# Two conditioned linear-attention layers on one core: each group of later loads moves one sequence later in the SyncE queue

## The chip, the cores and the metric

The kernel runs on one core of a Trainium2 chip. The metric is the device time of one execution in microseconds (us), taken as the median of several executions. Before the change it is 294.15 us (two runs, 293.57 and 294.74).

## The reference, cut to what matters

Sixteen sequences of 256 rows and 256 features pass through two layers of the same form, with other weights and another number of heads (8, then 16):

```python
xn = layernorm(x)                              # per row of 256 features
q, k, v = xn @ Wq + bq, xn @ Wk + bk, xn @ Wv + bv     # k and v masked
q = softmax(q per head); k = softmax(k over the sequence)
att = k^T v per head                           # small: 32x32 or 16x16
y = q att
scale, shift = split(silu(emb) @ W_emb + b_emb)    # one pair of rows per sequence
h = layernorm(y) * (1 + scale) + shift
x = x + silu(h) @ W_out + b_out
```

`emb` is the same for both layers, so scale and shift of both can be worked out at any time before they are used. They need `W_emb`, 512 by 512 numbers in float32, 1 MB for each layer.

## The kernel before, in words

An item is one sequence in one layer. There are 32 of them, 0 to 15 in layer 0 and 16 to 31 in layer 1, and each passes through a pipeline in which the engines work on different items at once. No planner decides at run time: each engine has its own list of steps, written out by hand, and takes them strictly in that order. Between engines only semaphores keep order.

What an item goes through, with the names used below. x is read into the tile `x_all`; VectorE takes its statistics (`x_statistics`, L898); z is the normalised row, split into two float16 parts, z_hi (ScalarE, L365) and z_lo (VectorE, L930). SyncE then has the DMA engines turn both parts (`turn_z_high`, L269, and `turn_z_low`, L277). TensorE multiplies the turned z by the weights: `project_k` (L1435) and `project_qv` (L1455, once for each half t of the rows). VectorE takes the mask row in `k_shift` (L943), ScalarE takes exponentials, TensorE turns them (L1469, L1499), forms the attention (L1527) and the output (L1541), and after a second normalisation projects out (L1488).

For each layer there is also work that is done once. `weight_rows` (L1370 to L1375) and `k_weights`, `qv_weights` on VectorE fold the first normalisation into the weights, from the tile `w_raw`. `film_products` (L1385) multiplies the condition by `wemb`, the tile of `W_emb`; VectorE copies the product out (`film_rows_out`, L862), `film_turned` (L1393) turns it and `film_columns` makes the columns that `condition` uses later.

SyncE (SP in the rows) issues nearly all DMAs, and all of them through one queue. It first issues the loads that the start needs (x of sequences 2 and 3, the weights of layer 0, and so on; ScalarE issues x of sequences 0 and 1), and then goes through a loop over s. In step s it issues the two turns of item s, the mask row of item s (from item 2 on), and then `later_loads(s)`, which for s from 0 to 7 loads what is needed later:

- s = 0: `w_raw` and `row_b` of layer 1 (768 KB and 384 KB)
- s = 1: x of sequences 4 and 5 (512 KB) and `wemb` of layer 0 (1 MB)
- s = 2: `wemb` of layer 1 (1 MB) and `wo_raw` of layer 0 (256 KB)
- s = 3, 4: x of sequences 6 to 8 and of 9 to 11 (768 KB each)
- s = 5, 6: x of 12 and 13 and of 14 and 15 (512 KB each)
- s = 7: `wo_raw` of layer 1 (256 KB)

What sets the order around the change: a turn waits until its z part is there (`z_hi_ready`, `z_lo_ready`) and until TensorE has finished `project_k` and both `project_qv` of the item two before, whose buffer it takes over (`turned_z_free`, L258 to L262). The mask row waits for `k_shift` of the item two before. A load waits for nothing of its own, so it is issued as soon as the steps ahead of it in the loop are.

Who waits for the loads: TensorE's list begins (L1545 on) with warm-up products, the projections of items 0 and 1, `attend(item(0))`, and then `film_products(0)`, which waits for `wemb` of layer 0, `project_k(item(2))`, `weight_rows(1)` and, later, `film_products(1)` just ahead of `project_k(item(3))`. VectorE's list has `x_statistics(item(4))`, which waits for x of 4 and 5, just ahead of `film_rows_out(0)`; and `x_statistics(item(6))`, which waits for x of 6 to 8, ahead of `q_shift(item(3))` and `k_shift(item(4))`.

Of the kernel before, what the change touches and what calls it, by code (L numbers as in the profile page):

```python
# [38 lines left out]
def two_layers(nc, x, cond_t, mask0_row, mask1_row, mask0_col, mask1_col, identity, indicators,  # L39
# [22 lines left out]
    with ctx:  # L62
# [121 lines left out]
        def item(index):  # L184
            return Item(index, B, L)
# [7 lines left out]
        def sequence_of(a):  # L193
            return x_all[:, a.sequence * N:a.sequence * N + N]


        @block.sync
        def _(sp):
            def load(tile, source, sem):
                sp.dma_start(tile, source).then_inc(sem, 16)  # L200

            def load_chunked(tile, source, chunks, sem):
                load(tile[:, :].rearrange("p (c n) -> p c n", c=chunks), source.rearrange("(c p) n -> p c n", p=P), sem)

            def load_sequences(first, n):
                load(x_all[:, first * N:(first + n) * N].rearrange("p (a t f) -> p a t f", a=n, t=T),
                     x_dram[:, first:first + n], x_in[first])

            load(col[:, :], columns, col_in)
            load_chunked(w_raw[0], w_in[0], C, w_in_s[0])  # L210
            load(row_b[0][:, :], rows[0].partition_broadcast(P), rows_in[0])
            load(cond[:, :], cond_t, cond_in)
            for i in range(2):
                load(m_row[i][:, :], mask0_row[i].partition_broadcast(P), m_row_in[i])
            load(m0c[:, :], mask0_col, vmask_in)
            load(m1c[:, :], mask1_col, vmask_in)
            for b in range(2, 4):
                load_sequences(b, 1)

            def mask_rows_to_dram():  # L220

                sp.wait_ge(mask_rows_made, L)
                for l in range(L):
                    sp.dma_start(mask_dram[l], m_add[l][:, :]).then_inc(mask_rows_out, 16)

            def later_loads(s):

                if s == 0:
                    load_chunked(w_raw[1], w_in[1], C, w_in_s[1])
                    load(row_b[1][:, :], rows[1].partition_broadcast(P), rows_in[1])  # L230
                if s == 1:
                    load_sequences(4, 2)
                    load_chunked(wemb[0], w_emb[0], EC, wemb_in[0])
                if s == 2:
                    load_chunked(wemb[1], w_emb[1], EC, wemb_in[1])
                    load_chunked(wo_raw[0], w_out[0], C, wo_in[0])
                if s == 3:
                    load_sequences(6, 3)
                if s == 4:
                    load_sequences(9, 3)  # L240
                if s == 5:
                    load_sequences(12, 2)
                if s == 6:
                    load_sequences(14, 2)
                if s == 7:
                    load_chunked(wo_raw[1], w_out[1], C, wo_in[1])

            def mask_row(a):

                j, p = a.index, a.parity  # L250
                if not a.first_two:
                    if j == 2:
                        sp.wait_ge(mask_rows_out, 16 * L)
                    sp.wait_ge(k_neg_ready, j - 1)
                    sp.dma_start(m_row[p][:, :], mask_dram[a.layer, a.sequence].partition_broadcast(P))\
                      .then_inc(m_row_in[p], 16)

            def turned_z_free(a):  # L258
                if not a.first_two:
                    sp.wait_ge(k_done, a.index - 1)  # L260
                    for t in range(T):
                        sp.wait_ge(qv_done[t], a.index - 1)  # L262

            def turn_z_high(a):

                j, p = a.index, a.parity
                sp.wait_ge(z_hi_ready, j + 1)
                turned_z_free(a)
                sp.dma_start_transpose(zt_hi[p][:, :].rearrange("p (m r) -> p m r", r=P), z_hi[p][:, :])\  # L269
                  .then_inc(zt_hi_in[p], 16)  # L270

            def turn_z_low(a):

                j, p = a.index, a.parity
                sp.wait_ge(z_lo_ready, j + 1)
                turned_z_free(a)
                sp.dma_start_transpose(zt_lo[p][:, :].rearrange("p (m r) -> p m r", r=P), z_lo[p][:, :])\  # L277
                  .then_inc(zt_lo_in[p], 16)

            def store(a):  # L280

                if a.layer == L - 1:
                    sp.wait_ge(x_new, a.index + 1)
                    sp.dma_start(out_dram[:, a.sequence:a.sequence + 1],
                                 sequence_of(a).rearrange("p (a t f) -> p a t f", a=1, t=T)).then_inc(out_out, 16)

            mask_rows_to_dram()

            for s in range(0, 44):

                if s < 32:
                    turn_z_high(item(s))
                if s < 32:
                    turn_z_low(item(s))
                if s < 32:
                    mask_row(item(s))
                    later_loads(s)
                if s >= 12:
                    store(item(s - 12))

            sp.wait_ge(out_out, 16 * B)
# [443 lines left out]
        def _(dve):  # L745
# [279 lines left out]
            def y_sums(a):  # L1025

                _, sums, r = y_views(a)
                if not a.first_two:

                    dve.wait_ge(y_n_ready, a.index - 1)  # L1030
                dve.wait_ge(y_done, a.index + 1)
                vec.reciprocal(r, sums).then_inc(y_rsum_ready, 1)

            def y_divide(a):

                j, p, l = a.index, a.parity, a.layer
                y, _, r = y_views(a)
                dve.wait_ge(y_rsum_ready, j + 1)
                if not a.first_two:

                    dve.wait_ge(y_bn, j - 1)
                    for t in range(T):
                        dve.wait_ge(y_z_ready[t], j - 1)
                vec.tensor_tensor(y_n[p][:, :].rearrange("p (t h d) -> p t h d", t=T, d=DH[l]), y,
                                  r.unsqueeze(3).to_broadcast([P, T, HEADS[l], DH[l]]), ALU.mult).then_inc(y_n_ready, 1)
# [730 lines left out]
```

## Time and profile before

| | |
|---|---|
| median of the runs | 294.15 us (293.57 to 294.74) |
| the profiled execution | 294.96 us, of which the span (first to last instruction) is 293.1 us |
| TensorE (PE) | busy 281.0 us, 96% of the span |
| VectorE (DVE) | busy 267.2 us, 91% |
| ScalarE (ACT) | busy 242.9 us, 83% |
| GpSimd (POOL) | busy 167.0 us, 57% |
| mean granted TensorE clock | 0.993 of full speed |
| bytes moved by DMA | 26.78 MB, mean 91 GB/s |

Each instruction of the profiled execution has a start, counted in us from the start of the span, and a duration. PE is the matrix product itself, PEld the loading of its stationary operand. SPq is SyncE's queue: there, a row is the issue of a DMA, not its movement of data; the time from the start of the issue to the landing of the data is listed apart. The chain of waits is the chain of work that ended last, followed back from the last instruction; "issue" in it is time in which the engine waited for nothing that the profile shows. The granted clock is 1.00 at full speed, 2.4 GHz, and about half of that where it has fallen to 1.2 GHz.

### The profile page before, as it was taken

What the parts mean: (1) busy time and instruction counts of PE and PEld (TensorE: products, weight loads), DVE (VectorE), ACT (ScalarE), POOL (GpSimd) and SP (SyncE); (2) the same over time, 40 slices, a digit from 0 to 9 for tenths busy, and PEclk for the clock granted to TensorE, in tenths of its full rate; (3) what the DMA queues carried; (4) which work ended last, traced back from release to release, by engine and by line L of the source; (5) the groups of instructions that cost most, each with busy time, mean ns of one, the idle gap of its engine ahead of it and who ended that gap; (6) DMA issues with size and microseconds to landing.
All of it is one profiled execution on the core that took longest, in us unless ns stands there. A gap on an engine that the chain in (4) does not pass through costs nothing.

```text
span 293.1 us, 9245 instructions
## 1 busy us (share of the span) xinstructions
PE 281.0 (96%) x2919; PEld 205.7 (70%) x2919; DVE 267.2 (91%) x835; ACT 242.9 (83%) x557; POOL 167.0 (57%) x332
## 2 busy tenths in 40 slices
PE   7988999999999999999999999999999999999863
PEld 3444766777777777777777777777777777788642
DVE  3796989999999999999999999999999998899964
ACT  2334657999998888889999999999999999898840
POOL 2223302657686667666666666656666663358972
PEclk9999999999999999999999999999999999999979
DMA  7599696683222222223223231222223333311213
GB/s 247 152 250 267 190 160 177 123 136 85 69 45 49 57 54 57 55 57 46 51 53 37 57 55 39 56 55 57 55 58 43 94 83 94 128 36 59 87 62 121
DMA packets 51489, 26.78 MB, mean 91 GB/s; under 512 B 36656, under 2 KB 49648, under 8 KB 51440
## 3 DMA queue, kind: packets, MB, share of 16 engines
q1 hardware_dynamic: 50544, 25.55, 36.7%
q10 hardware_dynamic: 896, 0.63, 0.7%
q8 instruction: 24, 0.39, 0.6%
q14 instruction: 25, 0.20, 0.3%
HBM read 13.55 MB, written 4.23 MB: 61 GB/s over the span
## 4 chain that ended last, share of the span: by engine, by line
PE 85%; DVE 5%; POOL 4%; issue 3%; DMA 2%; ACT 1%; ACTq 0%; POOLq 0%; DVEq 0%
PE ps_qv L1455 28%; PE ps_k L1435 14%; PE ps_eo L1488 12%; PE ps_y L1541 9%; PE ps_qy L1499 6%; PE ps_eo L1469 4%; PE ps_att L1527 4%; PE ps_qy L1510 4%; DMA x_all<-in_x 2%; DVE g_lo L1086 1%; POOL y_rstd L654 1%; DVE w_raw L806 1%; PE ps_y L1385 1%; PE ps_y L1375 1%; PE ps_y L1393 1%
## 5 line engine op out<-in xcount | busy, mean ns | idle before, releaser
L1455 PE MATMUL ps_qv<-w_hi,zt_hi 128*128 128x512 f16 x128 | 48.5, 379 | 1.5 <-DVE w_lo L839 1.0
L1455 PE MATMUL ps_qv<-w_lo,zt_hi 128*128 128x512 f16 x128 | 48.5, 379 | 0.0
L1455 PE MATMUL ps_qv<-w_hi,zt_lo 128*128 128x512 f16 x128 | 48.5, 379 | 0.0
L677 POOL TENSOR_TENSOR x_plus<-x_all,row_b 128x512 f32<-128x512 f32 x32 | 41.5, 1298 | 10.7 <-DVE x_all L1094 10.5
L634 POOL TENSOR_SCALAR x_ve<-x_mv 128x2 f32<-128x2 f32 x32 | 16.2, 506 | 52.7 <-DVE x_mv L909 52.5
L408 ACT ACTIVATE v<-ps_qv,item_col 128x256 f32<-128x256 f32 x64 | 29.1, 466 | 11.2 <-PE ps_qv L1455 8.3
L1488 PE MATMUL ps_eo<-wo_hi,g_hi 128*128 128x256 f16 x120 | 33.3, 277 | 3.2 <-DVE x_all L1094 1.8
L1435 PE MATMUL ps_k<-zt_hi,w_hi 128*128 128x256 f16 x128 | 34.9, 273 | 0.2 <-issue 0.2
L1435 PE MATMUL ps_k<-zt_hi,w_lo 128*128 128x256 f16 x128 | 34.9, 273 | 0.0
L1435 PE MATMUL ps_k<-zt_lo,w_hi 128*128 128x256 f16 x128 | 34.9, 273 | 0.0
L1541 PE MATMUL ps_y<-att_e,eq_t 128*128 128x132 f32 (+1 forms) x256 | 34.5, 278 | 0.0
L376 ACT ACTIVATE ek<-k_neg,k_neg_max 128x256 f32<-128x256 f32 x64 | 31.6, 497 | 2.0 <-DVE k_neg_max L943 2.0
L1488 PE MATMUL ps_eo<-wo_lo,g_hi 128*128 128x256 f16 x120 | 33.3, 277 | 0.0
L1488 PE MATMUL ps_eo<-wo_hi,g_lo 128*128 128x256 f16 x120 | 33.3, 277 | 0.0
L450 ACT ACTIVATE h<-ps_qy,item_col 128x256 f32<-128x256 f32 x64 | 32.5, 562 | 0.8 <-PE ps_qy L1510 0.8
L637 POOL TENSOR_TENSOR x_rstd<-x_ve,neg_half 128x2 f32<-128x2 f32 x32 | 30.7, 961 | 2.7
L1541 PEld LDWEIGHTS ps_y<-att_e,eq_t 128*128 128x128 f32 x256 | 31.6, 190 | 0.5
L651 POOL TENSOR_SCALAR y_ve<-y_mv 128x2 f32<-128x2 f32 x32 | 7.2, 226 | 41.8 <-DVE y_mv L1066 41.5
L898 DVE BATCH_NORM_STATS2 x_stats<-x_all 128x6 f32<-128x256 f32 x64 | 23.7, 411 | 3.7 <-DMA x_all<-in_x 3.7
L1094 DVE SCALAR_TENSOR_TENSOR x_all<-ps_eo,x_plus 128x512 f32<-128x512 f32 x30 | 20.6, 687 | 5.9 <-PE ps_eo L1488 5.9
L1086 DVE SCALAR_TENSOR_TENSOR g_lo<-g,g_hi 128x512 f16<-128x512 f32 x32 | 23.5, 735 | 2.3 <-ACT g_hi L472 2.3
L365 ACT ACTIVATE z_hi<-z 128x512 f16<-128x512 f32 x32 | 20.2, 630 | 5.9 <-DVE z L920 3.6
(104 smaller groups left out, 772.2 us busy)
## 6 DMA issues: line engine op xcount, KB each, us to landing
out<-x_all SPq DMA_DIRECT2D x16, 256.0 KB, 2.4
m_row<-mask_rows SPq DMA_DIRECT2D x30, 128.0 KB, 3.2
wemb<-in_w_emb SPq DMA_DIRECT2D x2, 1024.0 KB, 7.1
w_raw<-in_w_in SPq DMA_DIRECT2D x2, 768.0 KB, 5.3
x_all<-in_x SPq DMA_DIRECT2D x3, 512.0 KB, 5.0
x_all<-in_x SPq DMA_DIRECT2D x2, 768.0 KB, 6.9
row_b<-in_rows SPq DMA_DIRECT2D x2, 384.0 KB, 5.9
x_all<-in_x ACTq DMA_DIRECT2D x2, 256.0 KB, 4.8
```

The source lines that it names most:

```text
L376: last = nc.scalar.activation(part(ek[p], c), part(k_neg[p], c), ACT.Exp, scale=-1.0, bias=k_neg_max[p][:, c:c + 1], accum_out=k_sum[p][:, ...
L408: nc.scalar.activation(part(v[p], t), ps_qv[:, t * BANK + D:(t + 1) * BANK], ACT.Copy, scale=item_col[a.layer][:, m:m + 1]).then_inc(v_rea ...
L450: last = nc.scalar.activation(part(h[p], c), part(ps_qy, c), ACT.Identity, scale=item_col[a.layer][:, ab + 2 * c:ab + 2 * c + 1], bias=ite ...
L637: pool.tensor_tensor(x_rstd[p][:, :], x_ve[p][:, :], neg_half[:, :], ALU.pow).then_inc(x_powered, 1)
L677: pool.tensor_tensor(x_plus[p][:, :].rearrange("p (t f) -> p t f", t=T), sequence_of(a).rearrange("p (t f) -> p t f", t=T), row_b[a.layer] ...
L898: last = vec.bn_stats(x_stats[p][:, 6 * t:6 * t + 6], part(sequence_of(a), t))
L1086: vec.scalar_tensor_tensor(g_lo[p][:, :], g[p][:, :], G_SCALE, g_hi[p][:, :], ALU.mult, ALU.subtract)\
L1094: vec.scalar_tensor_tensor(sequence_of(a), out_bank(a)[:, :], 1.0 / OUT_SCALE, x_plus[p][:, :], ALU.mult, ALU.add).then_inc(x_new, 1)
L1435: last = mm(part(ps_k, d).rearrange("p (t s) -> p t s", t=T), w[l][:, c * W + d * P:c * W + (d + 1) * P], zz[p][:, :].rearrange("p (t c s) ...
L1455: last = mm(part(ps_qv, t, BANK), zz[p][:, (t * C + c) * P:(t * C + c + 1) * P], w[l][:, c * W + D:(c + 1) * W], start=(n == 0), stop=(n = ...
L1488: last = mm(part(out_bank(a), t), gg[p][:, c * S + t * P:c * S + (t + 1) * P], part(w[l], c), start=(n == 0), stop=(n == 3 * C - 1))
L1541: last = mm(ps_y[:, t * BANK + c * E:t * BANK + (c + 1) * E], eq_t[p][:, c * S + t * P:c * S + (t + 1) * P], part(att_e[l][p], c, E), star ...
```

## The change

`later_loads(s)` leaves the end of step s. Step s now issues, after its two turns and ahead of its mask row, the loads that step s - 1 issued before. All loads keep their order among each other, their sizes, their places in memory and their semaphores.

```diff
@@ -293,8 +293,9 @@
                 if s < 32:
                     turn_z_low(item(s))
                 if s < 32:
+                    if s > 0:
+                        later_loads(s - 1)
                     mask_row(item(s))
-                    later_loads(s)
                 if s >= 12:
                     store(item(s - 12))
```

In SyncE's queue, with t0h and t0l for the two turns of item 0, m2 for the mask row of item 2 and L0 for `later_loads(0)`:

```
before:  t0h t0l L0 | t1h t1l L1 | t2h t2l m2 L2 | t3h t3l m3 L3 | t4h t4l m4 L4
after:   t0h t0l | t1h t1l L0 | t2h t2l L1 m2 | t3h t3l L2 m3 | t4h t4l L3 m4
```

## Rows read from the trace of the kernel before

**Rows 1.** The page, busy time of the engines, and the chain of waits by engine.
```profile
PE 281.0 (96%) x2919; PEld 205.7 (70%) x2919; DVE 267.2 (91%) x835; ACT 242.9 (83%) x557; POOL 167.0 (57%) x332
...
PE 85%; DVE 5%; POOL 4%; issue 3%; DMA 2%; ACT 1%; ACTq 0%; POOLq 0%; DVEq 0%
```

**Rows 2.** Timeline of SyncE's queue, 14 to 60 us: start, duration, what is issued.
```profile
18.21 0.58 SPq L200 DMA_DIRECT2D x_all<-in_x  x1
18.84 0.51 SPq L200 DMA_DIRECT2D wemb<-in_w_emb  x1
...
24.36 1.19 SPq L277 DMA_TRANSPOSE zt_lo<-z_lo  x1
25.66 0.52 SPq L255 DMA_DIRECT2D m_row<-mask_rows  x1
26.22 0.43 SPq L200 DMA_DIRECT2D wemb<-in_w_emb  x1
...
32.63 1.19 SPq L277 DMA_TRANSPOSE zt_lo<-z_lo  x1
```

**Rows 3.** Chain of waits in order of time, 0 to 70 us: start, duration, what.
```profile
28.22 0.94 PE ps_y L1385 x8
29.16 0.19 issue
29.35 1.47 PE ps_k L1435 x12
...
39.10 0.99 PE ps_y L1385 x8
...
49.43 0.10 issue
```

**Rows 4.** DMA issues in short windows: size, us from issue to landing (last number).
```profile
x_all<-in_x SPq DMA_DIRECT2D x1, 512.0 KB, 4.9
...
wemb<-in_w_emb SPq DMA_DIRECT2D x1, 1024.0 KB, 7.9
...
wemb<-in_w_emb SPq DMA_DIRECT2D x1, 1024.0 KB, 6.4
...
w_raw<-in_w_in SPq DMA_DIRECT2D x1, 768.0 KB, 5.2
...
x_all<-in_x SPq DMA_DIRECT2D x1, 768.0 KB, 7.7
...
x_all<-in_x ACTq DMA_DIRECT2D x1, 256.0 KB, 2.9
```

**Rows 5.** Timeline of VectorE, 0 to 60 us; in brackets the idle time before.
```profile
26.23 0.74 DVE L898 BATCH_NORM_STATS2 x_stats<-x_all 128x6 f32<-128x256 f32 x2
29.21 0.69 DVE L862 COPY film_rows<-ps_y 128x512 f32<-128x512 f32 x1 [2.24 <-PE ps_y L1385]
...
31.93 0.67 DVE L930 TENSOR_TENSOR z_lo<-z,z_hi 128x512 f16<-128x512 f32 x1
...
39.11 0.69 DVE L930 TENSOR_TENSOR z_lo<-z,z_hi 128x512 f16<-128x512 f32 x1
...
46.69 0.73 DVE L898 BATCH_NORM_STATS2 x_stats<-x_all 128x6 f32<-128x256 f32 x2
```

**Rows 6.** Timeline of TensorE, 279 to 286 us.
```profile
282.74 0.39 PE L1488 MATMUL ps_eo<-wo_hi,g_hi 128*128 128x256 f16 x1 [1.70 <-DVE x_all L1094]
...
285.71 0.31 PE L1488 MATMUL ps_k<-wo_hi,g_lo 128*128 128x256 f16 x1
285.86 0.27 PE L1488 MATMUL ps_k<-wo_hi,g_hi 128*128 128x256 f16 x1
```

**Rows 7.** Windows, 284 to 286 us: engines, then granted clock, DMA share, GB/s.
```profile
284.00:286.00 2.00, 2.00 (x12) 1.44 (x11) 1.44 (x2) 0.15 (x1) 2.00 (x2) 0.56 0.58 195
```

**Rows 8.** Timeline of TensorE, the warm-up products at the start.
```profile
1.44 5.16 PE L1362 MATMUL ps_k<-warm 128*128 128x512 f16 x13 [1.44 <-DVE warm L751]
...
9.77 7.50 PE L1362 MATMUL ps_k<-warm 128*128 128x512 f16 x34
```

**Rows 9.** Windows, 30 to 32 us, columns as in the group of windows above.
```profile
30.00:32.00 2.00, 2.00 (x17) 1.83 (x15) 2.00 (x11) 1.41 (x5) 0.52 (x2) 1.00 1.06 390
```

## The prediction

> **What bounds the kernel now.** I read the busy times first. TensorE is busy for 281.0 of 293.1 us, and the chain of waits is TensorE for 85% of it [rows 1]. So a microsecond of new idle time on TensorE ahead of its last items is a microsecond of the result; there is almost no idle time in which to win it back. Next I read SyncE's queue around the moved loads [rows 2]. The reader is to see that it is not the issue of a load that costs, but when it may start: a load starts as soon as the turn ahead of it in the list has gone out, and the turn of z_lo goes out only when VectorE has made that z_lo. Before the change `wemb` of layer 0 goes out at 18.84, behind the turns of item 1. Then I read who uses it, in the chain by time [rows 3]: TensorE multiplies by `wemb` at 28.22, 9.4 us after that issue and with no wait in front. `wemb` took 7.9 us to land [rows 4], so it was there at 26.7, 1.5 us ahead of its use. That 1.5 us is all the slack there is; the load is about to move by 7.4 us.
>
> **The change part by part.**
>
> *Turns of item 1 ahead of `w_raw` of layer 1.* The turns leave a queue with nothing large in front and land sooner. This gains nothing: TensorE reaches `project_k` of item 1 straight from earlier products, so no wait for them stands in the chain. `w_raw` itself goes out behind the second turn, at 18.2, in the place that x of 4 and 5 had; its 5.2 us [rows 4] end at 23.4, and `weight_rows(1)` stands on TensorE behind `project_k` of item 2, which ends at 30.8 [rows 3]. Hidden: 0.
>
> *x of 4 and 5, and `wemb` of layer 0.* These now go out behind the turns of item 2. The second of those is issued at 24.36 and takes 1.19 us [rows 2]; nothing in front of it changes, so x goes out at 25.7 (the place of the mask row now) and `wemb` 0.6 us later, at 26.3. When does `wemb` land? The nearest rows are its own 7.9 us, behind the same x load but with a queue that still had other weights in it, and the 6.4 us of `wemb` of layer 1, behind only a mask row [rows 4]. They give 34.2 and 32.7. Neither is nearer than the other (the x load stands in front, but the queue is emptier), so I take the middle, 33.4. TensorE, which would multiply at 28.22, waits 5.2 us; the ends are 4.5 and 6.0. VectorE too waits, at `x_statistics` of item 4 (26.23 now), until x lands at about 25.7 + 4.9 = 30.6. That wait costs nothing more: the next step there, `film_rows_out(0)`, already waits for TensorE's product [rows 5], and now does so until 34.4. **+5.2.**
>
> *What stands behind that wait.* On TensorE everything: `project_k` of item 2, `weight_rows(1)`, and all later items. On VectorE the film copy, the maxima of q, z_lo of item 3. Nothing can overtake. One small wait goes: the 0.19 us in front of `project_k` of item 2, which is the arrival of its turned z_lo [rows 3]; with 5 us more that has long landed. **-0.2.**
>
> *TensorE's clock.* The trace shows what a pause does near the end. After pauses of 1.11 and 1.70 us with four small turns between, the first product of the next burst starts at 282.74; from there 14 products go by until 285.71, one per 0.21 us, where the next ones follow at about 0.11 (the granted clock in that stretch is 0.56, the 1.2 GHz level) [rows 6, 7]. So 2.97 us of work held 1.5 us worth: a loss of 1.4 us. The new pause is longer than those two together, so I expect the same fall and charge 1.4. The ends: 0, if the clock stays up; and 2.3, from the start of the kernel, where 13 warm-up products took 5.16 us and 34 later ones 7.50, so that those 13 at the later pace would have needed 2.9 [rows 8]. **+1.4.**
>
> *`wemb` of layer 1.* It now goes out behind the turns of item 3. From `film_products(0)` to z_lo of item 3 VectorE's work is unchanged, so that turn goes out 32.63 - 28.22 = 4.4 us after `film_products(0)` starts, is issued in 1.2, and the load takes 5.2 (768 KB behind a turn) to 6.4 us: 10.8 to 12.0, and up to 0.9 more if the film products themselves run at the lower clock. TensorE comes to its use 39.10 - 28.22 = 10.9 us after, less 0.2, plus the 1.4 of the clock: 12.1. So a wait of 0 to 0.8 us here, at most 2.3 with 7.9 us of landing.
>
> *x of 6 to 8.* It now goes out behind the turns of item 4. From the end of z_lo of item 4 (39.80) to `x_statistics` of item 6 (46.69) are 6.9 us [rows 5]. The turn takes 1.2, the load 5.2 to 7.7 us for 768 KB [rows 4]: 6.4 to 8.9, a wait of VectorE of 0 to 2.0. It would reach TensorE in full, since `project_qv` of item 4 at 49.5 stands behind `q_shift` of item 3 and waits 0.10 us there already [rows 3]. A wait at `film_products(1)` gives this load as much slack, so the two don't add. I take **+0.3** for both, near the low ends, because the queue is emptier than in the 7.7 us row.
>
> *Mask rows.* Each of items 2 to 8 is now issued behind a group of loads, about half a microsecond later per load on SyncE, and lands behind them. The one of item 2 lands just after `wemb`, but `k_shift` of item 2 stands on VectorE behind the film rows made from that `wemb` and behind z_lo of item 3, 2.7 us of work further on [rows 5]. The one of item 4 lands behind x of 6 to 8, and `k_shift` of item 4 stands behind `x_statistics` of item 6, which waits for that load anyway. Cover for the others is the rest of their item's VectorE work. Cost 0; without cover, a few tenths each.
>
> *The remaining loads* (x from 9 on, `wo_raw`) are used many items later: 0. The two turns of each item keep their places relative to the big loads, one item shifted: 0.
>
> **Sum:** 5.2 - 0.2 + 1.4 + 0.3 = +6.7 us. The profiled execution took 294.96 us, 0.3% above the median of the runs, 294.15; the added time does not scale with that, so I put it on the median: 300.9, rounded to **301.0**. About 2% is what a measurement of this kernel can tell from no change, so 300.0 is the line for slower.
>
> **The rivals.**
>
> *A, the queue drains faster.* With little in front, the 1.57 MB of x and `wemb` could go at the 390 GB/s of the fastest stretch [rows 9], 4.0 us, after a start of 2.2 (256 KB of x took 2.9 us at the very beginning, less 0.7 at that rate [rows 4]): landed at 31.9, a wait of 3.7. Sum 3.7 - 0.2 + 1.4 + 0.3 = 5.2, time 299.4. Against it: 768 KB took 5.2 us behind one turn, more than 2.2 + 2.0. Chance 0.16. The Trainium skill, "DMA: Bandwidth & Descriptors", section on the anatomy of one DMA, fits a transfer on the GpSimd path as about 2.0 us plus the bytes at 436 GB/s; carried over as an estimate, the landing would be at 31.3 and the sum 4.5. By that fit `w_raw` would have needed 3.8 us, where its row has 5.2, so the trace speaks against it.
>
> *B, the clock stays up.* 6.7 - 1.4, and some 0.2 more at `film_products(1)`, which then comes sooner: +5.5, time 299.7. Against it: the shorter pauses near the end did bring the clock down. Chance 0.13.
>
> *C, the second waits bite.* `film_products(1)` and `x_statistics` of item 6 cost together 3 us instead of 0.3, by the long landings: 303.6. For it: the 7.7 us row; against it: less traffic around. Chance 0.17.
>
> *D, not slower.* The wait at `film_products(0)` doesn't arise, because `wemb` lands by 28.2. That decides at 1.9 us after its issue; the shortest load of x, a quarter of the size, took 2.9. The price is then only the 0.2 gained: 294 to 295. That `wemb` could go out before z_lo of item 2 is made is excluded by the list. Chance 0.04; a real gain 0.02 within it.
>
> **How the numbers follow.** My forecast has 0.50; its own range, from a wait of 4.5 to 6.0 and a clock loss of 0.7 to 2.3, is 299.6 to 302.6. A tenth of it and nearly all of A and B lie under 300.0, C lies above. Slower: 0.45 + 0.17 + 0.03 = 0.65; within 2%: 0.33; faster: 0.02. The range reaches below A and B and above C, 298.4 to 304.2; D and a C with a fully cold clock are left out.
>
> **What would show it.** In the timeline of SyncE's queue, `wemb` of layer 0 at about 26.3 and `wemb` of layer 1 at about 39 to 40. On TensorE, an idle time of about 5 us in front of the first L1385, released by the `wemb` DMA; then products of half pace and a granted clock near 0.5 for about 3 us. On VectorE, an idle time in front of `x_statistics` of item 4 until about 30.6. At 60 us and later the same distances between items as before, about 6.7 us shifted. The prediction is wrong if TensorE's idle time at L1385 is under 3 us, if the shift grows after item 6, or if the end comes back to that of before although the wait is there.

## The result, and the profile after

The changed kernel takes 301.97 us (median of the comparison, 300.62 to 304.31), the kernel before 294.27 us beside it: a ratio of 1.026, with a 95% interval of 1.0235 to 1.0293. It is slower by 7.7 us, where 6.7 were forecast, and lies within the range. One slow execution of the changed kernel (732.25 us), and one of the kernel before in a later comparison (1004.63 us), stand outside these figures. The profiled execution took 301.42 us with a span of 299.6.

The line numbers of the changed kernel are those of before plus one; the experiments' differ by a few more. The busy times, from the page of the changed kernel:

```profile
PE 282.9 (94%) x2919; PEld 206.5 (69%) x2919; DVE 266.4 (89%) x835; ACT 242.8 (81%) x557; POOL 166.2 (55%) x332
```

The instructions are as many as before [rows 1], and TensorE is busy 1.9 us longer in a span that grew by 6.5. So most of the added time is idle time, and a part is the same work taking longer. Next, SyncE's queue in the changed kernel (start, duration, what is issued):

```profile
26.06 0.58 SPq L200 DMA_DIRECT2D x_all<-in_x  x1
26.68 0.51 SPq L200 DMA_DIRECT2D wemb<-in_w_emb  x1
...
39.04 1.19 SPq L277 DMA_TRANSPOSE zt_lo<-z_lo  x1
40.29 0.57 SPq L200 DMA_DIRECT2D wemb<-in_w_emb  x1
```

`wemb` of layer 0 goes out at 26.68 instead of 18.84 [rows 2], `wemb` of layer 1 at 40.29 instead of 26.22. The chain of waits of the changed kernel, in order of time (start, duration, what):

```profile
26.68 6.72 DMA wemb<-in_w_emb
33.40 0.25 issue
33.64 1.94 PE ps_y L1386 x8
35.58 2.67 PE ps_k L1436 x12
38.25 1.17 PE ps_y L1371 x4
...
46.24 0.59 PE ps_qy L1500 x4
46.83 0.99 PE ps_y L1386 x8
...
57.17 0.11 issue
```

The same wait in TensorE's timeline (in brackets the idle time before, and what ended it):

```profile
33.64 1.94 PE L1386 MATMUL ps_y<-wemb,cond_s 128*32 128x512 f32 x8 [4.96 <-DMA wemb<-in_w_emb]
```

And the first weight rows of layer 1 in the chain of the kernel before:

```profile
30.82 0.86 PE ps_y L1370 x4
```

A DMA now stands in front of the film products, where before there was none [rows 3]: `wemb` lands at 33.40 and the first film product starts at 33.64, after 4.96 us without work. The eight film products take 1.94 us where they took 0.94, `project_k` of item 2 takes 2.67 where it took 1.47, and the first weight rows 1.17 where they took 0.86. The second film product (46.83) follows its forerunner with no gap. From there on nothing more is lost: the distance from the second film product to the small "issue" wait is 10.34 us, against 49.43 - 39.10 = 10.33 before. The windows of the changed kernel (busy time of PE, PEld, DVE, ACT, POOL, then granted clock, DMA share, GB/s) show why the products are slow:

```profile
30.00:32.00 2.00, 0.00 (x0) 0.00 (x0) 0.75 (x2) 1.87 (x6) 0.00 (x0) 0.98 1.03 381
32.00:34.00 2.00, 0.36 (x4) 0.23 (x8) 0.00 (x0) 0.00 (x0) 0.00 (x0) 0.50 0.79 119
34.00:36.00 2.00, 2.00 (x11) 0.37 (x4) 0.36 (x1) 0.00 (x0) 0.00 (x0) 0.50 0.00 0
36.00:38.00 2.00, 2.00 (x11) 1.44 (x10) 2.00 (x8) 0.00 (x0) 0.18 (x1) 0.50 0.00 0
38.00:40.00 2.00, 2.00 (x11) 1.73 (x10) 1.94 (x7) 0.60 (x1) 1.59 (x6) 0.81 0.00 0
```

The granted clock is at its lower level, 0.50 or 1.2 GHz, from shortly before 32 us, still within the pause. By the 0.81 of the last window it is back up near 38.8, so some five microseconds of work run at the lower level. VectorE's timeline in the changed kernel (idle time before an instruction in brackets):

```profile
30.79 0.75 DVE L899 BATCH_NORM_STATS2 x_stats<-x_all 128x6 f32<-128x256 f32 x2 [4.02 <-DMA x_all<-in_x]
35.64 0.69 DVE L863 COPY film_rows<-ps_y 128x512 f32<-128x512 f32 x1 [4.09 <-PE ps_y L1386]
...
54.43 0.73 DVE L899 BATCH_NORM_STATS2 x_stats<-x_all 128x6 f32<-128x256 f32 x2
```

Its 4.02 us wait for x of item 4 is followed at once by 4.09 us for TensorE's product, so the second covers the first. `x_statistics` of item 6 waits for nothing.

At 73 us the changed kernel is 7.7 us late; its span is longer by 6.5. The rest of the difference arises at the very end. The chain of the kernel before, last pieces:

```profile
282.74 2.75 PE ps_eo L1488 x12
...
286.51 1.67 DVE g_lo L1086
...
288.31 1.49 PE ps_eo L1488 x12
...
289.82 0.69 DVE x_all L1094
```

And the chain of the changed kernel, last pieces:

```profile
290.47 1.96 PE ps_eo L1489 x12
292.42 2.51 PE ps_k L1489 x12
294.93 1.32 PE ps_eo L1489 x12
...
296.28 0.69 DVE x_all L1095
```

Both are at the same place at 282.74 and 290.47, 7.73 us apart. In the profiled execution of before the lower clock hit the first of the last three projections in full (2.75 us), and the last one then had to wait for g_lo; in that of after it hit a later one and no wait followed. So 1.3 us of that pair of profiles look like a draw of the end; the filled ends further down test it. The medians, 7.7 us apart, agree with the 7.73 at the start. A part of that agreement is chance, since 0.46 of the 7.73 is a late start of that one execution, which comes up again in the account of the prediction.

### The profile page after: what moved, and what is told of

It is laid out like the page before. It is cut to its first block, busy times and chain, and to the rows that moved or that the text cites. A ratio compares the mean times of both kernels' runs of the same rounds, so it can differ in the third digit from the quotient of the medians.

```text
span 299.6 us, 9245 instructions
## 1 busy us (share of the span) xinstructions
PE 282.9 (94%) x2919; PEld 206.5 (69%) x2919; DVE 266.4 (89%) x835; ACT 242.8 (81%) x557; POOL 166.2 (55%) x332
## 4 chain that ended last, share of the span: by engine, by line
PE 83%; DMA 5%; DVE 4%; POOL 3%; issue 2%; SPq 1%; ACT 0%; ACTq 0%; POOLq 0%; DVEq 0%
PE ps_qv L1456 27%; PE ps_k L1436 14%; PE ps_eo L1489 12%; PE ps_y L1542 9%; PE ps_qy L1500 6%; PE ps_eo L1470 4%; PE ps_qy L1511 4%; PE ps_att L1528 4%; DMA x_all<-in_x 2%; DMA wemb<-in_w_emb 2%; PE ps_y L1386 1%; POOL y_rstd L655 1%; PE ps_k L1489 1%; DVE w_raw L807 1%; PE ps_y L1376 1%
## 5 line engine op out<-in xcount | busy, mean ns | idle before, releaser
L635 POOL TENSOR_SCALAR x_ve<-x_mv 128x2 f32<-128x2 f32 x32 | 15.0, 468 | 60.5 <-DVE x_mv L910 60.3
L1436 PE MATMUL ps_k<-zt_lo,w_hi 128*128 128x256 f16 x128 | 35.5, 277 | 0.0
L1436 PE MATMUL ps_k<-zt_hi,w_lo 128*128 128x256 f16 x128 | 35.5, 277 | 0.0
L1436 PE MATMUL ps_k<-zt_hi,w_hi 128*128 128x256 f16 x128 | 35.5, 277 | 0.0
L1489 PE MATMUL ps_eo<-wo_hi,g_hi 128*128 128x256 f16 x120 | 32.9, 274 | 1.8 <-DVE x_all L1095 1.8
L1489 PE MATMUL ps_eo<-wo_lo,g_hi 128*128 128x256 f16 x120 | 32.9, 274 | 0.0
L354 ACT ACTIVATE z<-x_all,x_shift,x_rstd 128x256 f32<-128x256 f32 x32 | 19.2, 599 | 11.6 <-POOL x_shift L642 11.6
```

The lines of the kernel that those rows point to most:

```text
L1436: last = mm(part(ps_k, d).rearrange("p (t s) -> p t s", t=T), w[l][:, c * W + d * P:c * W + (d + 1) * P], zz[p][:, :].rearrange("p (t c s) ...
L1489: last = mm(part(out_bank(a), t), gg[p][:, c * S + t * P:c * S + (t + 1) * P], part(w[l], c), start=(n == 0), stop=(n == 3 * C - 1))
```

## The experiments

**Only the one group late.**

```diff
 # the kernel before
+                    if s == 2:
+                        later_loads(1)
                     mask_row(item(s))
-                    later_loads(s)
+                    if s != 1:
+                        later_loads(s)
```

> The kernel before, in which only the group of x of 4 and 5 and of wemb of layer 0 goes out one sequence later; the seven other groups keep their places. Theory (the whole loss comes from TensorE waiting for wemb of layer 0 and from the fallen clock behind it): as the changed kernel, 301.5 to 302.5 us, with a wait of about 5.0 us in front of the first film product. Rival 1 (the other groups and the mask rows behind them cost a share): 1 us or more below the changed kernel, under 301. Rival 2 (turns that land ahead of w_raw give something back in the changed kernel): above 302.5.

Measured: 301.25 us (300.71 to 301.88), ratio 1.0269 (1.0244 to 1.0295). The wait at the first film product is 4.9 us. The median lies between the theory's range (from 301.5) and rival 1's (under 301), 0.7 us below the changed kernel; the ratios, 1.0269 and 1.0264, have intervals that overlap almost wholly. So that one group carries nearly the whole loss. A share of some tenths of a microsecond for the other groups is not excluded here.

**All but that group late.**

```diff
 # the changed kernel
-                    if s > 0:
+                    if s > 0 and s != 2:
                         later_loads(s - 1)
+                    if s == 1:
+                        later_loads(1)
```

> The changed kernel with only the group of x of 4 and 5 and of wemb of layer 0 put back a sequence earlier, behind the turns of item 1; it now stands there behind w_raw and row_b of layer 1, so wemb lands later than in the kernel before (some 2.7 MB at about 350 GB/s from 18.6 us on, after a start of about 2.3: near 28.7). Theory: a wait of 0 to 1 us at the first film product, no fall of the clock, 294.2 to 295.5 us, though seven of eight groups are late. Rival (late groups and mask rows cost by themselves): 296 us or more.

Measured: 298.1 us (297.99 to 299.53), ratio 1.0173 (1.0142 to 1.0203). The theory's 294.2 to 295.5 is missed, and the time lies in the rival's range (296 or more). But the chain shows another cause than the rival's:

```profile
19.70 9.88 DMA wemb<-in_w_emb
29.58 0.24 issue
29.82 1.07 PE ps_y L1388 x8
30.89 1.34 issue
32.23 2.72 PE ps_k L1438 x12
```

The first two groups now go out one right behind the other. `wemb` takes 9.88 us to land, and TensorE waits 1.66 us for it, where I expected up to 1.0. The turn of z_lo of item 2, issued behind both groups, lands late; the DMA issues of this kernel, last number in us to landing:

```profile
zt_lo<-z_lo SPq DMA_TRANSPOSE x1, 7.8
```

It is issued at 24.31, lands at 32.1, and TensorE waits another 1.34 us for it. With these two short pauses the clock falls as well (`project_k` 2.72 us, granted clock 0.50 between 32 and 34 us). From the second film product on, this kernel keeps the distances of before. So what this kernel loses comes from the place of one late group, ahead of x and `wemb`; the next experiment takes it out of that place.

**The first two groups exchanged**, a cleaner form of the same question.

```diff
 # the changed kernel
-                    if s > 0:
+                    if s > 2:
                         later_loads(s - 1)
+                    if s == 1:
+                        later_loads(1)
+                    if s == 2:
+                        later_loads(0)
```

> The changed kernel with the first two groups exchanged: x of 4 and 5 and wemb of layer 0 go out behind the turns of item 1, w_raw and row_b of layer 1 behind the turns of item 2; the six other groups stay one sequence late, as in the changed kernel, with the mask rows behind them. Theory (late groups cost nothing where their data is used later than it lands, and mask rows behind loads cost nothing): wemb lands by 26, w_raw by 30.5, used at 30.7; 293.8 to 295.0, no wait at the first film product, granted clock 1.00 until the end of the item loop. Then wemb of layer 1, issued behind the turns of item 3, may come up to 1.5 us late at the second film product, as with the filled pause (1.0): up to 295.8. Rival (late groups and mask rows cost by themselves): 297 or more.

Measured: 294.36 us (294.0 to 295.73), ratio 1.0031 (1.0008 to 1.0053). Its chain:

```profile
28.28 0.93 PE ps_y L1390 x8
29.21 1.42 PE ps_k L1440 x12
30.63 0.14 issue
30.76 1.10 PE ps_y L1375 x4
...
39.27 0.34 issue
39.61 1.07 PE ps_y L1390 x8
```

`wemb` is in time, the turned z of item 2 too (no wait between 28.28 and 29.21 + 1.42), `w_raw` just so (0.14), and `wemb` of layer 1 is 0.34 us late. Seven groups and seven mask rows are late here. In the chain they cost 0.14 + 0.34, about half a microsecond, at the places named ahead; by the times it is 0.9 us (by the interval 0.2 to 1.6). So being late is cheap for them, but not free.

**Only x late, only `wemb` late.**

```diff
 # the kernel before; first form, then second: the call moves here out of later_loads(1)
+                    if s == 2:
+                        load_sequences(4, 2)
                     mask_row(item(s))
...
+                    if s == 2:
+                        load_chunked(wemb[0], w_emb[0], EC, wemb_in[0])
                     mask_row(item(s))
```

> The kernel before, in which only x of 4 and 5 goes out one sequence later; wemb stays in its place. Theory (VectorE's wait for x costs nothing only while TensorE waits longer for wemb): x lands near 30, film_rows_out of layer 0 ends near 31.5 instead of 29.8, TensorE waits about 0.8 us ahead of weight_rows of layer 1; 0.8 to 1.7 us over the kernel before, 295.1 to 296.0, no fall of the clock. Rival 1 (hidden): 294.0 to 294.6. Rival 2 (x and not wemb is what carries the loss): 299 or more.

Measured: 294.55 us (293.18 to 296.58), ratio 1.0027 (0.9996 to 1.0058). The median lies in the range of "hidden" (294.0 to 294.6) and under the theory's 295.1; the interval reaches up to 1.7 us of loss and does not separate them. The trace shows the theory's waits; the timeline of VectorE in this kernel:

```profile
30.22 0.75 DVE L899 BATCH_NORM_STATS2 x_stats<-x_all 128x6 f32<-128x256 f32 x2 [3.82 <-DMA x_all<-in_x]
30.89 0.68 DVE L863 COPY film_rows<-ps_y 128x512 f32<-128x512 f32 x1
```

and the list of who waited for whom, from 20 to 75 us:

```profile
PE ps_y L1371 <- DVE film_rows L863: 1.0, 1, 1.0
```

VectorE loses 3.8 us to x, TensorE 1.0, and the second film product comes at 40.16 instead of 39.10. Rival 2 is out.

> The kernel before, in which only wemb of layer 0 goes out one sequence later; x of 4 and 5 stays in its place. Theory (the wait is issue of wemb plus its landing, and x in front of it is a part of that): wemb goes out at about 25.6, 0.6 earlier than with x in front, and lands near 31.2 to 31.8; a wait of about 2.8 to 3.4 us at the first film product, less 0.2; the clock may fall for a shorter while, 0 to 2 us. Time 296.9 to 299.5. Rival (x in front costs nothing, only the issue time counts): as with the whole group late, 301 to 302. Rival 2 (the loss needs both loads late): 295 or less.

Measured: 299.08 us (298.45 to 299.74), ratio 1.0193 (1.0164 to 1.0222). Its chain:

```profile
25.50 5.75 DMA wemb<-in_w_emb
31.26 0.25 issue
31.50 1.87 PE ps_y L1386 x8
33.38 2.24 PE ps_k L1436 x12
```

`wemb` alone lands 5.75 us after its issue, the wait is 3.4 us, and the clock falls here too: 0.93 us more for the film products and 0.77 for `project_k`. The time and the wait came out as expected. With the whole group late the wait was 4.9: `wemb` went out 0.6 us later behind x and took 6.68 us to land. So x in front of `wemb` is worth about 1.5 us of the wait, and `wemb` itself the rest.

**The pause filled.**

```diff
 # the changed kernel, TensorE's list
             attend(item(0))
             weight_rows_read(0)
+            fill_pause(22)      # waits for k_shift of item 1, then 22 products of warm into ps_k
             film_products(0)
```

> The changed kernel with 22 warm-up products (0.216 us each, 4.75 us) on TensorE in the pause ahead of the first film product; they compute nothing that is used. Theory (the products after the pause are slow because the clock fell in it): granted clock 1.00 through 28 to 42 us, eight film products in about 0.95 us instead of 1.94, project_k of item 2 in 1.3 to 1.5 instead of 2.67; time 2.5 us under the changed kernel, about 299.5. Rival (they are slow for another reason, such as reading data that has just landed, or the clock costs nothing since VectorE sets the pace there): 301.5 to 302.5.

Measured: 299.97 us (298.99 to 300.73), 2.0 us under the changed kernel. The chain of this kernel:

```profile
28.09 4.85 PE ps_k L1363 x22
32.95 1.00 PE ps_y L1391 x8
33.94 1.42 PE ps_k L1441 x12
...
43.63 1.02 issue
44.66 1.06 PE ps_y L1391 x8
```

And two of its windows, columns as above:

```profile
32.00:34.00 2.00, 2.00 (x15) 0.49 (x14) 0.00 (x0) 0.00 (x0) 0.00 (x0) 1.00 0.56 104
34.00:36.00 2.00, 2.00 (x16) 1.81 (x15) 1.99 (x6) 0.00 (x0) 0.00 (x0) 1.00 0.00 0
```

Same data, and landed about as late (4.6 us after TensorE gets there, in the changed kernel 4.7), but at full clock: the film products take 1.00 us and `project_k` 1.42. The clock is the cause of the slow products. But not all of their 2.5 us came back, because now a new wait appears: 1.02 us at the second film product, for `wemb` of layer 1 (issued at 38.66, landed 5.9 us later). In the changed kernel the slow products had covered it.

The Trainium skill, "TensorE: Matmul & The Clock Gate", section "Why this matters for your kernels", advises against long idle gaps between bursts of products, since the clock then returns to half rate. The granted clock of 0.50 behind the pause of 4.96 us, and of 1.00 with the pause filled, agree with it. In the kernel with all groups late but one, two pauses of 1.66 and 1.34 us already brought it down.

**The end filled, before and after.**

```diff
 # the end of TensorE's list; fill_tail(n) puts n products of warm into ps_qv
             project_out(item(28))
+            fill_tail(4)
             turned_y_read(30)
             turn_y(item(31))
+            fill_tail(6)
             out_read(27)
             project_out(item(29))
             project_out(item(30))
+            fill_tail(4)
             out_read(29)
```

> The kernel before with unused warm-up products (0.216 us each, into the free ps_qv) in TensorE's pauses near the end: 4 ahead of the last turn of y, 6 ahead of the wait for item 27's residual, 4 ahead of the last output projection. Theory (the clock falls in those pauses in a part of the executions, which costs 1.2 to 1.4 us there and makes the spread of the times): granted clock 1.00 in all runs, all runs near the fastest of the kernel before, 292.8 to 293.4. Rival (the end is set by VectorE and GpSimd, so the clock costs nothing there): 294.2, spread as before. Rival 2 (the fillers delay what stands behind them): 295 or more.

Measured: 293.23 us (292.95 to 293.48, ten runs), the kernel before beside it 293.45 (293.07 to 295.16); ratio 0.9986 (0.9972 to 1.0001). Windows of this kernel:

```profile
282.00:284.00 2.00, 1.59 (x15) 1.16 (x14) 2.00 (x5) 0.77 (x2) 1.24 (x1) 1.00 0.24 81
284.00:286.00 2.00, 2.00 (x18) 1.46 (x16) 1.91 (x3) 0.63 (x1) 2.00 (x3) 1.00 0.56 186
```

The clock stays up (0.56 in the second of these windows before [rows 7]) and the spread shrinks from 2.1 to 0.5 us. The long times of the kernel before go with a lost clock: in this comparison all its executions above 293.8 us have a mean granted clock of 0.993 or 0.994, and all but one of the others 0.999 or 1.0. Since 11 of the 19 kept it, the medians hardly differ.

> The kernel before with the filled end once more, to settle whether it beats the kernel before, whose runs fall in two groups (near 293.3 with the clock kept, near 294.5 with it fallen at the end). Theory: median 293.1 to 293.3 whatever the draw, 0.2 to 1.0 us under the median of the kernel before by how many of its executions lose the clock. Rival (no difference): within 0.1 us of the kernel before.

Measured: 293.47 us (292.72 to 293.84, twelve runs), before 293.59; ratio 0.9983 (0.9965 to 1.0001). The theory's 293.1 to 293.3 is missed, and the medians are 0.12 us apart, close to the rival's 0.1. Both intervals just reach 1. That the filled end is faster than the kernel before is likely, by 0.1 to 0.2%, and not established; that it is steadier is seen in both comparisons.

> The changed kernel with the same unused products in TensorE's pauses near the end. Theory (the profiled execution of the changed kernel lost 7.7 us by item 7 and won 1.2 back at the end only because the clock fell at another place there): with the end kept at full clock the difference to the kernel before with the same fillers is the full loss of the start, 7.3 to 7.7 us; time 300.3 to 300.9. Rival (1.2 us are really won back behind a late start): difference of about 6.5, under 299.8.

Measured: 301.79 us (300.19 to 302.0), 8.6 over the kernel before with the same fillers. The rival (6.5) is out: nothing is won back behind the late start. The number is above the 7.3 to 7.7 expected. In the profiled execution (302.0) `wemb` took 7.78 us to land where the changed kernel's profile has 6.72, and the wait was 6.03 instead of 4.96. The fillers stand far behind that place, so I take this as a spread between executions; why the landing differs is open.

**Both pauses filled.**

```diff
 # the changed kernel with the filled end
+            fill_pause(22)
             film_products(0)
```

> The changed kernel with unused products in the pause ahead of the first film product (22) and in the pauses near the end (14), so that the clock stays up throughout. Theory (the loss is the wait for wemb, about 5 us, less 0.2, plus about 1.0 at the second film product, which the fallen clock otherwise covers): 5.6 to 6.2 us over the kernel before with filled end (293.2), 298.8 to 299.4, spread under 1 us. Rival (more than these two waits is lost): 300 or more. Rival 2 (the second wait is hidden further on): under 298.5.

Measured: 299.49 us (299.39 to 299.65), 6.0 to 6.3 us over the two medians of the kernel before with the filled end (293.23 and 293.47), at the upper end of the 5.6 to 6.2 expected and 0.1 us above the 299.4. In its profile `wemb` lands at 33.83, 0.4 us after the changed kernel's, and the second wait is 0.70. With the clock held throughout, what is left is the wait for `wemb` and the wait behind it: TensorE gets there at about 28.4 and starts at 33.87, which makes 5.4, less 0.2, plus 0.70, or 5.9.

## Why the prediction was right, and where it was not

**What bounds the kernel.** As forecast: idle time on TensorE near the start comes out at the end in full. The 7.7 us at the second film product are 7.7 us at 290 us.

**The first wait.** Forecast 5.2 us, with x landing at 30.6 and `wemb` at 33.4. Measured: 4.96 us idle, x used at 30.79, `wemb` at 33.40. The landing time hit, partly by chance: the load went out 0.4 us later than I had it, because the first x loads of that execution landed 0.46 us later and the whole start with them, and took 6.7 us instead of 7.1. The 0.25 us between landing and first product were not in the forecast, and the late start of 0.46 took more than that off again. Kernels with the same order of loads up to there gave 6.6 to 7.8 us.

**The small wait that goes.** Forecast 0.2, measured 0.19: `project_k` of item 2 starts at 35.58, where the film products end.

**The clock: the term that was mis-sized.** Forecast 1.4 us, measured 1.94 - 0.94 = 1.00 on the film products, 2.67 - 1.47 = 1.20 on `project_k` and 1.17 - 0.86 = 0.31 on the first weight rows, together 2.5, a little above the upper end I gave (2.3). The step that failed is the choice of the row: I took the loss from the end of the kernel [rows 6], where the lower clock had begun before the products and ended 2.97 us into them. Here some five microseconds of work run at it. Neither figure is a constant: with the same wait (4.93), the kernel with only the one group late lost 0.82 + 0.89 = 1.7 us. There the film products took 1.76 us and `project_k` 2.36: by the 0.73 of its window from 32 to 34 us the clock fell near 32.9, after the products had begun (32.67). The upper end of 2.3 came from [rows 8], where the products run at half pace while the granted clock of 0 to 6 us reads 1.00, so those rows show a pace and not the clock. Rival B's condition, that the clock stays up, did not hold in any kernel here that left its pause for `wemb` empty (1.66 to 6.03 us).

**The second waits.** Forecast 0.3 together, measured 0 and 0. The mechanism was right but the two terms are not independent: the slow products delay TensorE's arrival at the second film product, and `wemb` of layer 1 lands in that time. With the clock up the first of these waits is there, 1.02 us in one kernel and 0.70 in the other, where rival B had allowed 0.2 more than the 0.3. For x of 6 to 8 the wait is 0 in all of these kernels.

**The rest.** Turns that land ahead of `w_raw` gained nothing that the times show, and the mask rows and the other groups cost too little to be seen here: with only the one group late the loss is the same within the intervals. The sum: 5.0 - 0.2 + 2.5 is 7.3, and with 0.46 for the late start of that execution 7.8; 7.73 is what the chain shows at the second film product. The forecast of 6.7 came as near as it did in part by luck: the clock was 1.1 short, the first wait 0.2 and the second waits 0.3 too long.

**The range.** Its terms give 4.5 - 0.2 + 0.7 + 0.3 = 5.3 at the low end, which is 299.45 on the median and not 299.6. Nothing else hangs on it.

**The rivals.** A (faster draining, a wait of 3.7) did not come: 381 GB/s were reached between 30 and 32 us, but the load took 6.7 us. The estimate that I carried over from the Trainium skill, "DMA: Bandwidth & Descriptors", section on the anatomy of one DMA, had the landing at 31.3 (and a sum of 4.6, not 4.5); measured 33.4. For `wemb` by itself it would give 4.4 us, where 5.75 were measured with x in its old place, so on this queue the measured rows are to be used. B fell with the granted clock of 0.50, C with the missing second waits, D with the first.

## What to carry to other kernels

A load without a wait of its own still has one: whatever stands ahead of it in its queue. Before moving it, find when that goes out, add the landing time from the same kernel's rows, and compare with the first use; the slack here was 1.5 us and the move 7.4. The pause that the late load put on TensorE cost its length and then the slow clock behind it, and the slow products hid the next late load, so the two terms must not be added or removed one at a time.

## What the runs showed of the hardware that I had not expected

- With two empty pauses of 1.66 and 1.34 us and 1.07 us of products between them, the clock fell (all groups late but the one). At the end of the kernel pauses of 1.11 and 1.70 us with four small turns between did it in some executions of the same kernel and not in others, which spread its times over some 2 us; fourteen unused products of 0.2 us in those pauses kept the spread to 0.5 and 1.1 us.
- A turn through the DMA engines that lands in 2.3 us with no large load ahead (z_lo of item 2 in the changed kernel) took 7.8 us where x and `wemb`, 1.5 MB issued ahead of it in the same queue, had still to land.
- The same 1 MB load with the same x load ahead of it took 6.6 to 7.8 us in executions of kernels that differ only elsewhere.
